# A recurrence on one core: stacked value operand, bonus added on VectorE, context stores issued by ScalarE

## The chip, the cores and the metric

The kernel runs on one core of a Trainium2 chip. The time is that of one execution on the device, in microseconds (us); the number given is the median of several runs. A core has TensorE (PE, matmuls, with its weight loads shown as PEld), VectorE (DVE), ScalarE (ACT), GpSimd (POOL) and SyncE (SP, which here only issues transfers). Each engine works through its own instructions in their written order, and they wait for each other by semaphores.

## What is computed

Two layers follow each other. The first takes 16 sequences of 100 tokens with 512 channels (32 heads of 16) through a time-mixing block whose core is a recurrence, and then a channel-mixing block. The second lets the result attend, with 16 heads, to a context of 361 rows a sequence, and ends in an MLP. The recurrence and its surroundings are:

```python
def step(s, inp):
    k_l, v_l, w_l, r_l = inp
    a = k_l[..., :, None] * v_l[..., None, :]
    out = jnp.einsum('bhs,bhst->bht', r_l, faaaa * a + s)
    s_new = a + w_l[..., None] * s
    return (s_new, out)
_, outs = jax.lax.scan(step, s0, seq)
# then: group norm of y, times silu gate, @ Wo.T, residual; channel mixing:
rr = sigmoid(xr2 @ fWr.T); kk = square(relu(xk2 @ fWk.T)); x = x + rr * (kk @ fWv.T)
# second layer: keys and values of the context and of x
kv = (concatenate([ctx, x], axis=1) @ kv_w + kv_b)
```

The part `faaaa * a` is called the bonus: it is v times the sum over a head of r * k * faaaa.

## The kernel before

The stages are: normalisation and the projections k, v, r, w, g (loops over four groups of 400 tokens); the recurrence; channel mixing, in which group g is worked on beside the opening of group g+1; attention; MLP. Projections are made in fp32r: each operand is split into a high part (a ScalarE copy to fp32r) and a low part (raw minus high, on VectorE or GpSimd), and `exact` (L729 to L731) makes three matmuls of them.

**The recurrence** goes through 16 tiles T (group and block of 128 channels, 400 tokens), each of four units U = 4T + q, each unit in two halves h. Of one half unit the order of work is: TensorE spreads the values of two heads' rows over 128 partitions into two PSUM banks (`spread_values`, L817 the high part, L818 the low part on top); ScalarE writes the start states into them (`start_states`, L1276); VectorE multiplies by k (`outer`, L1732) and scans over the tokens (`scan`, L1741) into one of four ring buffers. GpSimd then weighs the whole unit by r (L1609, "weighting"), and three units later TensorE sums the heads (`sum_states`, L829) into bank 4. With the fourth unit it adds the bonus by four more matmuls with a unit matrix (L833). The bonus comes from a product on GpSimd (`rk`, L1566), a matmul (`sum_bonus`, L840), a ScalarE copy (L1291) and a second product on GpSimd (L1583). ScalarE copies the finished y out of bank 4 (L1284).

**The context work** is put between the spreads. In tile T TensorE makes keys and values of context T-1 in eight slots, one after each half unit: four key chunks of 12 matmuls (slots 0 to 3) and three value chunks of 12 (slots 4 to 7), in banks 6 and 7 in turn. ScalarE copies each chunk out (`keep_ctx_keys`, L1310, into four `k_out`; `keep_ctx_values`, L1319, into two `v_out`), and SyncE issues the stores. Context 15 is made in the opening of the channel mixing, before group 0 is mixed (`channel_mixing(None, 0)`). ScalarE splits the next context in unit 1 (`split_ctx`, L1303), and GpSimd makes its low part in unit 2 (`low_ctx`, L1575). The values for the next tile are split by ScalarE in unit 0 (L1298), their low part is made by GpSimd in unit 1 (`low_v`, L1570).

**Around group 0 of the channel mixing** the weights w_o, w_fr, w_fk, w_fv and w_q are loaded and split. Their low parts are made by VectorE (`low_off`, L1753), w_fv's in the opening, w_q's behind the y_lo operations of group 1 (L1788). The projection by w_fv stands behind the back-spreading of group 1's norms (L918). The means of a group are L905, the variance of the second norm L936.

## Time and profile before

| | us |
|---|---|
| median of 3 runs (1819.69 to 1822.68) | 1821.67 |
| the profiled execution, own time | 1822.12 |
| its span in the profile | 1820.3 |
| TensorE busy in the span | 1661.3 (91%) |
| VectorE busy | 1050.2 (58%) |
| ScalarE busy | 708.8 (39%) |
| GpSimd busy | 519.7 (29%) |
| the recurrence, first spread to last y copy | 340.8 to 784.8 |

The chain of work that ended last lies to 78% on TensorE and to 9% on VectorE. Shares over the whole span say little about one stage; the rows further down are read stage by stage. Matmuls are pipelined, so the distance between the starts of two groups is what TensorE needs for the first of them. A bracket behind a row is the idle time of its engine just before it and who ended it; "issue" stands where the profile shows nobody.

### The profile page before, as it was taken

The numbers are of one execution on the slowest core, as the hardware profiler recorded it, in microseconds if no ns is written. First come the engines' busy times: TensorE is split into PE (matmuls) and PEld (weight loads), VectorE is DVE, ScalarE is ACT, GpSimd is POOL, SyncE is SP. The second block draws the span as 40 slices with busy tenths as digits, with TensorE's granted clock in tenths as the row PEclk, the third lists the DMA queues.
The fourth block names the chain that finished last, engine by engine and source line by source line (L and its number), as shares of the span: only waits on it lengthen the run. The fifth ranks groups of instructions, "written<-read, shape, count | busy, mean of one in ns | idle before, by whom it ended". The sixth has DMA issues, their size and how long they took to land.

```text
span 1820.3 us, 26815 instructions
## 1 busy us (share of the span) xinstructions
PE 1661.3 (91%) x10608; PEld 1294.9 (71%) x10608; DVE 1050.2 (58%) x1788; ACT 708.8 (39%) x1487; POOL 519.7 (29%) x262
## 2 busy tenths in 40 slices
PE   4799999689999999989898978999999879999998
PEld 2678788466666666656787766766766658898998
DVE  3826535467887888855655543777878634322221
ACT  2343442422322223324333244788787722221211
POOL 0504404387777777710000011011000001111121
PEclk7698898799999999989989988999999879999999
DMA  4020220823343343222202025534443440202010
GB/s 164 18 91 37 73 87 29 311 85 110 115 142 110 114 142 99 88 96 95 77 21 84 20 90 143 129 113 113 110 120 99 154 153 1 72 1 72 0 36 19
DMA packets 115042, 165.27 MB, mean 91 GB/s; under 512 B 25072, under 2 KB 95344, under 8 KB 114928
## 3 DMA queue, kind: packets, MB, share of 16 engines
q1 hardware_dynamic: 113120, 162.07, 27.9%
q8 instruction: 79, 1.29, 0.3%
q10 hardware_dynamic: 1808, 1.62, 0.3%
q14 instruction: 35, 0.29, 0.0%
HBM read 106.78 MB, written 56.89 MB: 90 GB/s over the span
## 4 chain that ended last, share of the span: by engine, by line
PE 78%; DVE 9%; issue 5%; ACT 3%; DMA 2%; POOL 2%; SPq 0%; DVEq 0%; POOLq 0%; ACTq 0%
PE ps_all L729 19%; PE ps_all L731 17%; PE ps_all L730 17%; PE ps_all L1053 3%; PE ps_all L1042 3%; PE ps_all L1128 3%; PE ps_all L829 3%; PE ps_all L817 2%; PE ps_all L1069 2%; DVE masked_s L1890 2%; PE ps_all L818 1%; PE ps_all L760 1%; DVE mixed_lo L1682 1%; ACT probs L1459 1%; DMA res_in<-x_mid 1%
## 5 line engine op out<-in xcount | busy, mean ns | idle before, releaser
L1609 POOL TENSOR_TENSOR ring<-ring,rec_in 128x1600 f32<-128x1600 f32 x64 | 232.8, 3637 | 104.0 <-DVE ring L1741 104.0
L1741 DVE TENSOR_TENSOR_SCAN ring<-rec_in,ps_all 128x400 f32<-128x400 f32 x256 | 238.8, 974 | 8.5
L1459 ACT ACTIVATE probs<-masked_s,row_min 100x472 f32<-100x472 f32 x256 | 174.3, 682 | 61.7 <-DVE row_min L1890 60.5
L1890 DVE CUSTOM_DVE_ANT_0 masked_s<-ps_all,mask_r 100x472 f32<-100x472 f32 x256 | 155.4, 645 | 63.3 <-PE ps_all L1042 63.3
L1732 DVE TENSOR_TENSOR ps_all<-rec_in,ps_all 128x792 f32<-128x792 f32 x128 | 124.6, 973 | 109.4 <-ACT ps_all L1276 109.4
L1644 POOL TENSOR_TENSOR hid_hi<-hid,one 128x400 fp32r<-128x400 f32 x64 | 54.7, 855 | 354.2 <-ACT hid L1528 354.2
L1958 DVE TENSOR_TENSOR hid_lo<-hid,hid_hi 128x400 fp32r<-128x400 f32 x64 | 36.8, 575 | 200.2 <-POOL hid_hi L1644 200.2
L1528 ACT ACTIVATE hid<-ps_all,vec 128x400 f32<-128x400 f32 x64 | 38.1, 596 | 258.2 <-PE ps_all L731 258.2
L1558 POOL TENSOR_TENSOR mixed_raw<-mixed_raw,ext 128x1600 f32<-128x1600 f32 x16 | 68.0, 4282 | 211.5 <-DVE mixed_raw L1695 211.5
L1053 PE MATMUL ps_all<-heads_sb,probs 100*124 100x100 f32 x1024 | 111.9, 252 | 7.4 <-ACT pT L1465 4.9
L1053 PEld LDWEIGHTS ps_all<-heads_sb,probs 100*124 100x124 f32 x1024 | 96.9, 139 | 22.5 <-issue 11.2
L729 PE MATMUL ps_all<-mid_hi,w_hi 128*128 128x400 f32 x256 | 90.4, 353 | 12.0 <-DVE mid_lo L1949 9.3
L729 PE MATMUL ps_all<-ctx_hi,w_ck_hi 128*128 128x364 f32 x256 | 92.9, 363 | 6.9 <-POOL w_ck_lo L1579 6.5
L1615 POOL TENSOR_TENSOR kk_raw<-kk_raw 128x400 f32<-128x400 f32 x16 | 14.2, 900 | 277.8 <-ACT kk_raw L1387 277.8
L730 PE MATMUL ps_all<-mid_hi,w_lo 128*128 128x400 f32 x256 | 88.9, 347 | 0.0
L731 PE MATMUL ps_all<-mid_lo,w_hi 128*128 128x400 f32 x256 | 88.6, 346 | 0.0
L730 PE MATMUL ps_all<-hid_hi,w_lo 128*128 128x400 f32 x256 | 88.0, 344 | 0.0
L731 PE MATMUL ps_all<-hid_lo,w_hi 128*128 128x400 f32 x256 | 87.9, 343 | 0.0
L729 PE MATMUL ps_all<-hid_hi,w_hi 128*128 128x400 f32 x256 | 87.9, 343 | 0.0
L731 PE MATMUL ps_all<-ctx_lo,w_ck_hi 128*128 128x364 f32 x256 | 85.5, 334 | 0.0
L730 PE MATMUL ps_all<-ctx_hi,w_ck_lo 128*128 128x364 f32 x256 | 85.5, 334 | 0.0
L729 PE MATMUL ps_all<-w_cv_hi,ctx_hi 128*124 128x512 f32 (+1 forms) x192 | 82.3, 429 | 0.0
(286 smaller groups left out, 4131.8 us busy)
## 6 DMA issues: line engine op xcount, KB each, us to landing
rec_mid<-rec_out SPq DMA_DIRECT2D x16, 800.0 KB, 3.6
rec_in<-rec_mid SPq DMA_DIRECT2D x16, 800.0 KB, 4.5
v_mid<-v_out SPq DMA_DIRECT2D x48, 248.0 KB
val_sb<-v_mid SPq DMA_DIRECT2D x16, 744.0 KB
k_mid<-k_out SPq DMA_DIRECT2D x64, 182.0 KB, 3.4
key_sb<-k_mid SPq DMA_DIRECT2D x16, 728.0 KB, 5.5
ctx_raw<-ctxT SPq DMA_DIRECT2D x16, 722.0 KB, 8.2
w_raw<-w_mlp SPq DMA_DIRECT2D x8, 1024.0 KB, 10.6
```

The costliest lines, as they stand in the source:

```text
L729: mm(ps, weights[0], moving[0], start=first, stop=False)
L730: mm(ps, weights[1], moving[0], start=False, stop=False)
L731: return mm(ps, weights[0], moving[1], start=False, stop=last)
L829: last = mm(bank[4][32 * i:32 * i + 32, 0:GT], window[:, col:col + 32], ring[X % RING][:, i, :], start=q == 0, stop=False)
L1053: done = nc.tensor.transpose(bank[4 + a % 2][0:KT_W, k * LEN:(k + 1) * LEN], src[0:LEN, k * KT_W:(k + 1) * KT_W], ident[0:LEN, 0:LEN])
L1459: af(probs[M % 2 * 4 + a][0:LEN, 0:KEYS], masked_s[a][0:LEN, :], ACT.Exp, bias=row_min[0:LEN, M % 2, a:a + 1], scale=-1.0, accum_out=row_s ...
L1558: tt(m, m, ext[:, :, :, 1:LEN + 1], ALU.add).then_inc(mixed_ready.sem, 1)
L1609: tt(ring[U % RING], ring[U % RING], spread(rec_in[T % CT][:, 2, :], 1, 4), ALU.mult).then_inc(weighed.sem, 1)
L1644: tt(hid_hi[f % 4], hid[f % 4], one.broadcast_to([P, GT]), ALU.mult).then_inc(hid_hi_set.sem, 1)
L1732: v.tensor_tensor(vals, spread(by_seq(rec_in[ct][:, 0, :])[:, :, 0:LEN - 1], 1, 2), vals, ALU.mult).then_inc(outer_ready.sem, 1)
L1741: last = v.tensor_tensor_scan(ring[U % RING][:, i, :], w, bank[i][:, 0:GT], 0.0, ALU.mult, ALU.add)
L1890: v.tensor_tensor_reduce(masked_s[a][0:LEN, :], bank[a][0:LEN, 0:KEYS], mask_r[s % 2][0:LEN, :], 1.0, MASKED, ALU.add, ALU.min, accum_out= ...
```

## The change

Names: v_dup holds the values twice, once for the high and once for the low part; `sign` is 1 or -1 and `is_low` 0 or 1 by groups of 32 partitions.

1. The values are loaded by four transfers a tile into v_dup, on which rows 0 to 31 and 32 to 63 (and 64 to 95, 96 to 127) hold the same values. ScalarE makes v_hi (plus or minus the rounded value) and v_low (zero or the value) in unit 1, GpSimd adds them in unit 3 into v_pair, whose rows are then the high part, or the low part. A spread is one matmul over 64 rows a bank instead of two over 32.
2. The bonus is multiplied by v on VectorE straight from PSUM and added to the sum there, on VectorE too. L833 and the ScalarE copies of y and bonus are gone, and GpSimd's second product.
3. ScalarE issues the context stores itself, each a slot later; v_out has three buffers. It splits the next context in unit 2 instead of unit 1.
4. Tile 15 has no context work. Contexts 14 and 15 are made in the opening of the channel mixing. Since the context's buffers now lie where w_fv was, w_fv and w_q are loaded behind the last context store; w_fv's low part is made in the step of group 0, just ahead of w_q's.

```diff
             def spread_values(U, h):
-                for i in (2 * h, 2 * h + 1):
-                    rows_i = slice(32 * i, 32 * i + 32)
-                    mm(bank[i][:, 0:GT], pick_r[rows_i, q, :], v_hi2[T % 2][rows_i, :], start=True, stop=False)
-                    last = mm(bank[i][:, 0:GT], pick_r[rows_i, q, :], v_lo2[T % 2][rows_i, :], start=False, stop=True)
+                for j in range(2):
+                    rows_j = slice(64 * j, 64 * j + 64)
+                    last = mm(bank[2 * h + j][:, 0:GT], pick_r[rows_j, q, :], v_pair[T % 2][rows_j, h, :], start=True, stop=True)
...
             def sum_states(X):
-                if q == 3:
-                    pe.wait_ge(bonus_ready.sem, T + 1)
-                    for i in range(4):
-                        last = mm(bank[4][32 * i:32 * i + 32, 0:GT], ident[:, 32 * i:32 * i + 32], bonus, start=False, stop=True)
...
-                        if U >= QUADS:
+                        if QUADS <= U < ALL_UNITS - QUADS:
                             context(U // QUADS - 1, U % QUADS * HALF + h)
...
+            def high_v(T):
+                act.wait_ge(v_in.sem, 16 * 4 * (T + 1))
+                if T > 0:
+                    act.wait_ge(v_lo_set.sem, T)
+                af(v_hi[:, :, 1:GT], v_dup, ACT.Copy, scale=sign).then_inc(v_hi_set.sem, 1)
+                af(v_low[:, :, 1:GT], v_dup, ACT.Copy, scale=is_low).then_inc(v_hi_set.sem, 1)
...
+            def store_ctx(s, i):
+                act.wait_ge(ctx_kept.sem, ctx_kept.at(s, i + 1))
+                if i < CT:
+                    act.dma_start(k_mid[s, :, i, :], k_out[i]).then_inc(ck_stored.sem, 16)
+                else:
+                    act.dma_start(v_mid[s, :, i - CT, :], v_out[i - CT][0:KT_W, :]).then_inc(cv_stored[i - CT].sem, 16)
...
-                    if q == 0 and T + 1 < TILES:
+                    if q == 1 and T + 1 < TILES:
                         high_v(T + 1)
-                    if q == 1:
+                    if q == 2:
                         split_ctx(T)
...
+            def pair_v(T):
+                pool.wait_ge(v_hi_set.sem, v_hi_set.at(T))
+                if T >= 2:
+                    pool.wait_ge(vals_full.sem, vals_full.at(QUADS * (T - 1) - 1))
+                tt(v_pair[T % 2], v_low, v_hi.bitcast(F32), ALU.add).then_inc(v_lo_set.sem, 1)
...
-                if q == 1 and T + 1 < TILES:
-                    low_v(T + 1)
                 if q == 2:
                     low_ctx(T)
-                if q == 3:
-                    bonus_values(T)
+                if q == 3 and T + 1 < TILES:
+                    pair_v(T + 1)
...
+            def add_bonus(T):
+                v.tensor_tensor(y_out[:, T % 2, :], bank[4][:, 0:GT], bonus, ALU.add).then_inc(y_ready.sem, 1)
+            def weigh_bonus(T):
+                v.tensor_tensor(bonus, bank[5][:, 0:GT], rec_in[T % CT][:, 1, :], ALU.mult).then_inc(bonus_ready.sem, 1)
...
+            sp.wait_ge(ck_stored.sem, 16 * CT * SEQS)
             for n in range(3):
-                store_ctx_values(SEQS - 1, n)
+                sp.wait_ge(cv_stored[n].sem, 16 * SEQS)
+            sp.dma_start(w_off_s[3][2], rows(w_off[3])).then_inc(weights_in[3].sem, 16)
             sp.dma_start(w_off_s[4][2], rows(w_q)).then_inc(weights_in[4].sem, 16)
...
                 if g == 0:
+                    low_off(3)
                     low_off(4)
```

The first place is GpSimd in tile 1 of the recurrence, from the weighting of unit 0 (ring is the state buffer that is weighed) to the weighting of unit 3. Before:

```order
L1609 TENSOR_TENSOR ring_152<-ring_152,rec_in_145 128x1600 [waits scanned]
L1570 TENSOR_TENSOR v_lo_0_162<-rec_in_146,v_hi_0_160 128x399 [waits v_hi_set]
L1609 TENSOR_TENSOR ring_153<-ring_153,rec_in_145 128x1600 [waits scanned]
L1575 TENSOR_TENSOR ctx_lo<-ctx_raw,ctx_hi 128x4x361 [waits h_hi_set]
L1609 TENSOR_TENSOR ring_154<-ring_154,rec_in_145 128x1600 [waits scanned]
L1583 TENSOR_TENSOR bonus<-bonus,rec_in_145 128x400 [waits bonus_out]
L1609 TENSOR_TENSOR ring_155<-ring_155,rec_in_145 128x1600 [waits scanned]
```

And GpSimd in the same tile of the changed kernel:

```order
L1635 TENSOR_TENSOR ring_155<-ring_155,rec_in_147 128x1600 [waits scanned]
L1635 TENSOR_TENSOR ring_156<-ring_156,rec_in_147 128x1600 [waits scanned]
L1605 TENSOR_TENSOR ctx_lo<-ctx_raw,ctx_hi 128x4x361 [waits h_hi_set]
L1635 TENSOR_TENSOR ring_157<-ring_157,rec_in_147 128x1600 [waits scanned]
L1600 TENSOR_TENSOR v_pair_164<-v_low,v_hi 128x800 [waits vals_full,v_hi_set]
L1635 TENSOR_TENSOR ring_158<-ring_158,rec_in_147 128x1600 [waits scanned]
```

The operation on the next tile's values moved from behind the first weighting to behind the third, after the context's low part, and the bonus product is gone.

The second place is VectorE in the step of group 0 of the channel mixing, where it gates group 1 (y_raw), makes y_lo and goes on to rr, the product with the fv projection. Before:

```order
L1785 SCALAR_TENSOR_TENSOR y_raw<-y_raw,vec,gate 128x400 [waits y_scaled] x3
L1788 TENSOR_TENSOR y_lo<-y_raw,y_hi 128x400 [waits y_hi_set] x4
L1753 TENSOR_TENSOR w_q_lo<-w_q_raw,w_q_hi 128x2048 [waits kvrg_hi]
L1797 TENSOR_TENSOR rr<-ps_all,rr 128x400 [waits rr_ready,r2_0_full]
L1797 TENSOR_TENSOR rr<-ps_all,rr 128x400 [waits rr_ready,r2_1_full]
```

And VectorE there in the changed kernel:

```order
L1835 SCALAR_TENSOR_TENSOR y_raw<-y_raw,vec,gate 128x400 [waits y_scaled] x3
L1838 TENSOR_TENSOR y_lo<-y_raw,y_hi 128x400 [waits y_hi_set] x4
L1803 TENSOR_TENSOR w_fv_lo<-w_fv_raw,w_fv_hi 128x2048 [waits kvrg_hi]
L1803 TENSOR_TENSOR w_q_lo<-w_q_raw,w_q_hi 128x2048 [waits kvrg_hi]
L1848 TENSOR_TENSOR rr<-ps_all,rr 128x400 [waits rr_ready,r2_0_full]
```

The low part of w_fv came here from the opening; TensorE waits for it before the fv projection.

## Rows read from the trace of the kernel before

**Rows 1.** Table of stretches: stretch, length, busy time of each engine, granted clock, DMA.

```profile
560.82:588.14 27.32, 27.31 (x162) 17.72 (x158) 22.19 (x25) 7.71 (x19) 20.61 (x8) 1.00 0.39 123
341.40:361.50 20.10, 9.34 (x34) 3.72 (x35) 19.46 (x22) 6.92 (x13) 13.18 (x10) 0.50 0.98 360
751.40:784.80 33.40, 30.12 (x194) 18.59 (x190) 22.70 (x25) 10.33 (x21) 23.38 (x8) 1.00 0.35 110
839.70:843.10 3.40, 3.40 (x6) 1.33 (x4) 3.33 (x7) 1.61 (x3) 0.00 (x0) 0.50 0.69 173
```

**Rows 2.** Timeline, TensorE, tile 8: start, length, engine, line, operation, tiles, [idle before].

```profile
560.82 0.45 PE L817 MATMUL ps_all<-v_hi,pick_r 32*128 32x400 f32 x2
561.11 0.34 PE L818 MATMUL ps_all<-v_lo,pick_r 32*128 32x400 f32 x2
...
577.29 0.45 PE L817 MATMUL ps_all<-v_hi,pick_r 32*128 32x400 f32 x2
...
580.17 0.88 PE L829 MATMUL ps_all<-ring,heads_sb 128*32 128x400 f32 x8
...
581.65 0.45 PE L817 MATMUL ps_all<-v_hi,pick_r 32*128 32x400 f32 x2
...
587.34 0.88 PE L829 MATMUL ps_all<-ring,heads_sb 128*32 128x400 f32 x8
588.15 0.45 PE L817 MATMUL ps_all<-v_hi,pick_r 32*128 32x400 f32 x2
```

**Rows 3.** Timeline, VectorE, first half unit of tile 8.

```profile
564.22 0.99 DVE L1732 TENSOR_TENSOR ps_all<-rec_in,ps_all 128x792 f32<-128x792 f32 x1 [3.01 <-ACT ps_all L1276]
565.31 1.86 DVE L1741 TENSOR_TENSOR_SCAN ring<-rec_in,ps_all 128x400 f32<-128x400 f32 x2
```

**Rows 4.** Timeline, ScalarE: the last transfer issue at the start, split and value copy.

```profile
5.49 0.45 ACTq L1186 DMA_DIRECT2D heads_back_sb<-heads_back  x1
...
573.34 1.40 ACT L1303 ACTIVATE ctx_hi<-ctx_raw 128x1444 fp32r<-128x1444 f32 x1
...
578.93 0.60 ACT L1319 ACTIVATE v_out<-ps_all 124x512 f32<-124x512 f32 x1 [0.79 <-PE ps_all L731]
```

**Rows 5.** Timeline, GpSimd, tile 8.

```profile
573.63 0.89 POOL L1570 TENSOR_TENSOR v_lo<-rec_in,v_hi 128x399 fp32r<-128x399 f32 x1
...
579.26 3.29 POOL L1575 TENSOR_TENSOR ctx_lo<-ctx_raw,ctx_hi 128x1444 fp32r<-128x1444 f32 x1
582.50 3.64 POOL L1609 TENSOR_TENSOR ring<-ring,rec_in 128x1600 f32<-128x1600 f32 x1
586.09 1.05 POOL L1583 TENSOR_TENSOR bonus<-bonus,rec_in 128x400 f32<-128x400 f32 x1
```

**Rows 6.** Timeline, TensorE, first spread of the recurrence.

```profile
340.76 0.46 PE L817 MATMUL ps_all<-v_hi,pick_r 32*128 32x400 f32 x4 [3.91 <-POOL v_lo L1570]
```

**Rows 7.** Timeline, TensorE, after three waits, and stretch 809.0 to 815.8.

```profile
782.64 0.88 PE L829 MATMUL ps_all<-ring,heads_sb 128*32 128x400 f32 x8 [2.67 <-POOL ring L1609]
...
810.04 0.67 PE L729 MATMUL ps_all<-y_hi,w_o_hi 128*128 128x400 f32 x1 [3.19 <-issue]
...
1551.22 0.45 PE L729 MATMUL ps_all<-mid_hi,w_hi 128*128 128x400 f32 x1 [2.62 <-DVE w_lo L1932]
...
809.00:815.80 6.80, 5.76 (x17) 5.75 (x18) 3.72 (x4) 0.15 (x1) 0.00 (x0) 0.50 0.00 0
```

**Rows 8.** Timeline, TensorE, opening of the channel mixing.

```profile
831.31 0.70 PE L729 MATMUL ps_all<-w_cv_hi,ctx_hi 128*124 128x512 f32 x1
...
839.36 3.95 PE L905 MATMUL ps_all<-y_raw,heads_sb 128*128 128x400 f32 x6 [2.02 <-issue]
844.26 0.45 PE L729 MATMUL ps_all<-xr_hi,w_fr_hi 128*128 128x400 f32 x1 [0.95 <-DVE xr_lo L1827]
```

**Rows 9.** Timeline, TensorE and VectorE, step of group 0.

```profile
870.17 0.50 PE L729 MATMUL ps_all<-kk_hi,w_fv_hi 128*128 128x400 f32 x1
...
874.95 2.29 DVE L1753 TENSOR_TENSOR w_q_lo<-w_q_raw,w_q_hi 128x2048 fp32r<-128x2048 f32 x1
```

More of the change, by code:

```diff
@@ L179, in rwkv_perceiver @@
         eps = sb("eps", [P, 2])
-        one = sb("one", [P, 1])
+        one, sign, is_low = (sb(n, [P, 1]) for n in ("one", "sign", "is_low"))
         std = sb("std", [P, GT])
@@ L227, in rwkv_perceiver @@
         w_off_at = mem.word
-        w_off_s = [mem.split(f"w_{n}", [P, CT, C]) for n in ("o", "fr", "fk", "fv")]
-        w_q_at = mem.word
-        w_off_s.append(mem.split("w_q", [P, CT, C]))
+        w_off_s = [mem.split(f"w_{n}", [P, CT, C]) for n in ("o", "fr", "fk")]
+        w_fv_at = mem.word
+        w_off_s += [mem.split(f"w_{n}", [P, CT, C]) for n in ("fv", "q")]
         mem.at(phase_at)
@@ L520, in _, with load_values @@
             sp.wait_ge(v_ready.sem, v_ready.at(GROUPS - 1))
-            for ct in range(CT):
+            def load_values(T):
+                g, ct = divmod(T, CT)
+                if T > 0:
+                    sp.wait_ge(v_lo_set.sem, T)
+                src = rec_mid[1, ct, :, g * GT:(g + 1) * GT - 1].rearrange("(h p r) n -> p r h n", h=HALF, p=2)
+                for p in range(2):
+                    for d in range(2):
+                        row = 64 * p + 32 * d
+                        sp.dma_start(v_dup[row:row + 32], src[p]).then_inc(v_in.sem, 16)
+            load_tile(0, 0)
+            load_values(0)
+            for ct in range(1, CT):
                 load_tile(0, ct)
@@ L628, in _ @@
             sp.wait_ge(ck_stored.sem, 16 * CT * SEQS)
-            for p in range(2):
-                sp.wait_ge(cv_stored[p].sem, 16 * (2 - p) * SEQS)
+            for n in range(3):
+                sp.wait_ge(cv_stored[n].sem, 16 * SEQS)
             def load_q(s):
@@ L986, in channel_mixing @@
                 if g is None:
-                    for i in (1, 2):
+                    for m in range(CT):
+                        ctx_keys(SEQS - 1, m)
+                    for i in range(3):
                         ctx_values(SEQS - 1, i, (0, 1, 2, 3))
@@ L1326, in _ @@
             high_v(0)
-            for U in range(ALL_UNITS + SUM_LAG):
+            for U in range(ALL_UNITS):
                 T, q = divmod(U, QUADS)
@@ L1380, in channel_mixing @@
                 if g is None:
-                    for m in range(CT):
-                        keep_ctx_keys(SEQS - 1, m)
+                    for m in (1, 2, 3):
+                        put_ctx_keys(SEQS - 2, m)
                 if g is not None:
```

184 lines of the change are left out of this document (100 added, 84 removed).

## The prediction

> **What bounds the kernel now.** I read the stretch table of tile 8 first [rows 1]. From the first value spread of tile 8 to the first of tile 9 (560.82 to 588.15) TensorE is busy 27.31 of 27.32 us at full clock; VectorE is busy 22.2, ScalarE 7.7, GpSimd 20.6. The TensorE timeline [rows 2] shows no wait in it, so TensorE sets the tile. VectorE does wait, 3.01 us for ScalarE [rows 3], which had itself waited for a store of `v_out`; that wait is real, but TensorE runs on meanwhile, so curing it is worth nothing while TensorE is the bound. The recurrence has 16 such tiles, 13 of them (2 to 14) like this one. Tile 0 has no context work and is set by VectorE, about 2.8 us a half unit, with the clock at 0.50 [rows 1].
>
> **What the change takes from TensorE.** A spread is two waves of matmuls, the first starting at 560.82 and the second at 561.11 [rows 2]. With high and low part stacked in one 64-row operand one wave is left, which saves about 0.28 a half unit, 2.25 a tile. The sum with the bonus takes 580.17 to 581.65, 1.48; a sum without it 587.34 to 588.15, 0.81 [rows 2]. So the removed bonus matmuls save 0.67. TensorE's own work falls to 27.32 - 2.25 - 0.67 = 24.4 us.
>
> **What it puts on the others.** VectorE gets two 128x400 operations a tile. The nearest row is its product over 128x792, 0.99 [rows 3]: half of it, 0.5, from below, the whole from above; I take 0.55, since they have half its columns. VectorE then has 8 x 2.83 (a product and two scans) + 1.1 = 23.7 a tile, still under 24.4; with the upper bound 24.6, as much as TensorE. ScalarE gets one extra split and seven DMA issues a tile. The nearest row is a ScalarE issue of 0.45 at the kernel's start [rows 4]; 3.2 us more on an engine that is busy 7.7 of 27.3 fits in its idle time, and no issue stands between the second half of unit 2 and the context split. The lost cover would cost at most 0.5 a half unit. The stores themselves move the same bytes. The Trainium skill (DMA: Bandwidth & Descriptors, "Issuing engines are not separate DMA queues") says that another issuing engine saves only the sequencer's time; by it, too, this part is worth nothing on its own.
>
> **Where the stall goes.** GpSimd works strictly in its written order, and that order changes. Before, the low part of the next tile's values stood in unit 1 and took 0.89, ready at 574.5, some 13.6 us before its use [rows 5]. Now the stacked sum stands in unit 3, behind the context's low part and the weighting of unit 2; and the context's low part waits for ScalarE's split, which moved from unit 1 to unit 2, behind the first value copy. TensorE's first spread of the next tile waits for that stacked sum. I add this path from the spread at 577.29 (unit 2, second half):
> - to the start of the value copy, 578.93 [rows 4], less one wave: 1.36
> - the copy, 0.50 until the next ScalarE operation can start (0.60 long [rows 4])
> - the split, 1.40 [rows 4], and a handover of 0.05
> - context's low part, 579.26 to 582.50: 3.24; weighting of unit 2, to 586.09: 3.59 [rows 5]
> - the stacked sum. 399 elements took 0.89 and 1444 took 3.29 [rows 5], 2.30 ns an element, so 800 elements take 1.81. From below the cost is 0.89 if length did not count, from above 2.12 by the rate of the bonus product (1.05 for 400)
> - handover to TensorE, 0.15.
>
> Together 12.1 us. TensorE itself needs, from the same spread to the next tile, 588.15 - 577.29 = 10.86, less three waves and the bonus: 9.35. So it stands idle 2.75 us at each tile boundary. From the first spread to 577.29 it needs 16.47 less five waves, 15.07. The tile is then 15.07 + 12.1 = 27.2 us: the gain of 2.9 is taken back by a new wait of 2.75, and the tile is 0.15 shorter. With the bounds of the stacked sum the tile is 26.3 to 27.5.
>
> **The clock.** The new wait brings another cost. In tiles 2 to 14 TensorE has no wait of this size before. Elsewhere the trace has five waits of 2.5 to 3.2 us at full clock, from 782.64 to 1551.22 [rows 7]. After 782.64 and 1551.22 the clock held (the sum at 782.64 lasts 0.88 as at 580.17). After the other three, that at 810.04 among them, it fell to 0.50 (1.2 GHz), for 6.8 us each; from 810.04 to 815.8 that costs half of 5.8, 2.9 us of work. Three of five times 2.9 to 3.1 is 1.8 a boundary; falls half as long are in the trace too (839.7 to 843.1 [rows 1]), so I take 1.5, with 0 and 3.0 as ends. The loss falls on the 15.07, thus on the path: 13 x 1.5 = 19.5 us. The Trainium skill (TensorE: Matmul & The Clock Gate, "HAM oscillation — how this bites in real kernels") describes a loop in which the wait of every iteration lets the next one start cold. By that rule every boundary falls, a rival below; two of five rows speak against it.
>
> **Start and end of the stage.** The first spread waited for `v_lo` until 340.76 [rows 6]. Now two ScalarE copies of about 0.86 stand for one of 0.52, and 1.81 for 0.89 on GpSimd: 2.1 later. In tiles 0 and 1 the same GpSimd operations stand ahead of the first context chunk, with the sums 0.9 longer each, while TensorE saves 2.9 in tile 1 only to wait for the next stacked sum: net +2.8 for both with the start. The 13 full tiles give -2.0. Tile 15 has no context work now: 33.4 us from first spread to the end [rows 1] become 0.7 + 8 x 2.83 + 1.1 + 3.64 (last weighting) + 0.1 + 0.88 + 0.1 + 0.55 = 29.7, so -3.7. Recurrence without clock: -2.9.
>
> **Behind the recurrence.** Two contexts instead of one are computed in the opening of the channel mixing. Context 14 takes 4 key chunks of 2.2 and 3 value chunks of 2.8, 17.3 us. Part of it fills waits: two of its key chunks stand where one stood, the y_hi copies no longer wait for two chunks at half clock, and the first projection loses its cold start. Against this the stage starts with the clock at 0.50, as tile 0 shows for such a light tile [rows 1]. Up to the variance matmuls I take this as even. Between the variance matmuls and the first projection of group 0 now stand 7 chunks (17.3) where 2 stood (831.31 to 837.34, 6.0). From there to the projection at 844.26 are 6.9 us, in which only the means of group 1 stand, 3.95 long at half clock and some 1.7 at full [rows 8]; 5.2 is slack. So 17.3 - 6.0 - 5.2 = +6; with the part before it that I took as even, 0 to 10.
>
> Then `w_fv`: its load waits for all context stores, and its low part moves on VectorE behind the y_lo operations of group 1, ahead of `w_q`'s. Before, TensorE began the fv projection at 870.17; the first weight part that VectorE makes behind those y_lo operations ends at 874.95 + 2.29 = 877.24 [rows 9], and now that part is `w_fv`'s. Now TensorE has to wait for it: +7.1, nothing beside it.
>
> **The sum.** 1822.1 (the profiled execution, 0.4 above the median) - 2.9 + 19.5 + 6 + 7.1 = 1851.8; against the median, 1851.
>
> **The rivals.**
> - *The clock holds at the boundaries.* For it: two of five waits. 1822.1 - 2.9 + 6 + 7.1 = 1832, between 1827 and 1838.
> - *It falls at every boundary* for 6.8 us: 13 x 3.0 = 39 in place of 19.5, 1871.
> - *The GpSimd path is hidden, and the kernel is faster.* The point that decides is the path of 12.1 from the second spread of unit 2: if it is under 9.35, the tile is TensorE's 24.4. For it: 3.24 and 3.59 are the only large terms and both are taken beside a busy VectorE. Against it: no order of waits lets either overlap. Price: 13 x -2.9 = -38, so 1822.1 - 38 + 2.8 - 3.7 + 6 + 7.1 = 1796.
> - *The two costs behind the recurrence vanish* (context 14 and `w_fv` fit into waits) while the clock holds: 1819, no change.
>
> **How the numbers follow.** Forecast, clock falls at part of the boundaries, 0.42 (1838 to 1865); at all of them 0.12; clock holds 0.23; no change 0.08; hidden path 0.15. The measurement tells about 0.2% (3.6 us) from no change. Slower 0.77, same 0.08, faster 0.15. A range of 1826 to 1872 holds the first three; it leaves out the faster case and part of the unchanged one.
>
> **What would show each step.** In the profile after: the first spread of each tile (now of `v_pair`) with a wait on the GpSimd sum of about 2.75, 14 times; tile starts 27.2 us apart where the clock is 1.00 and up to 3 us more where it is not; spreads with one wave; GpSimd's stacked sum at 1.8; VectorE waiting at tile starts no longer for `v_out` but for the spread; 17 us of context matmuls before the projection of group 0; a TensorE wait of about 7 on `w_fv_lo`. I am wrong if tile starts are 24.5 apart, if the stacked sum ends before TensorE's last sum of the tile, or if the wait is there and the clock stays at 1.00.

## The result and the profile after

The changed kernel takes 1854.17 us (median of 5 runs, 1853.08 to 1860.16), beside 1821.02 us for the kernel before (median of 5, 1818.08 to 1822.68). The ratio is 1.0192, with a 95% interval of 1.0177 to 1.0207: the change costs 33 us. The profiled execution took 1853.34 us, with a span of 1851.4 us, 31.1 more than before. The forecast was 1851.

First the table of stretches of the changed kernel (columns as in [rows 1]): a tile at full clock, a tile with a short fall of the clock, one with a longer fall, the 13 tiles 2 to 14 together, and tile 15 up to the first mean product behind the recurrence.

```profile
428.69:456.36 27.67, 25.19 (x134) 16.59 (x134) 23.35 (x26) 8.16 (x18) 20.57 (x8) 1.00 0.44 134
571.15:600.25 29.10, 26.59 (x135) 17.83 (x135) 23.44 (x26) 8.15 (x18) 20.55 (x8) 0.94 0.42 129
540.69:571.15 30.46, 27.98 (x134) 18.91 (x134) 23.45 (x26) 8.27 (x18) 20.50 (x8) 0.89 0.39 121
401.13:776.12 374.99, 342.52 (x1744) 228.09 (x1744) 304.50 (x338) 111.89 (x237) 267.09 (x92) 0.95 0.43 135
776.12:806.86 30.74, 17.21 (x74) 4.30 (x74) 23.71 (x27) 2.78 (x9) 21.89 (x7) 0.50 0.18 58
```

The same 13 tiles in the kernel before:

```profile
397.00:751.41 354.41, 353.79 (x2059) 229.77 (x2055) 289.19 (x313) 106.01 (x250) 268.19 (x104) 1.00 0.38 118
```

Read the first number behind the length, TensorE's busy time. Before, it fills the tiles: 353.79 of 354.41 us. After, even the tile at full clock has 2.5 us in which TensorE does nothing (25.19 of 27.67), and the 13 tiles are 20.6 us longer. The tiles' first spreads start 27.6 us apart four times (tiles 2 to 5), then about 29.1 seven times (28.95 to 29.16) and 30.5 twice (tiles 6 to 14). So tiles 2 to 5, each behind such a wait, ran at full clock, and all nine later ones had a fall.

TensorE's timeline at tile 8 shows where the 2.5 us are, and what a single wave (one pass of matmuls over different rows at the same time) costs:

```profile
588.08 0.45 PE L828 MATMUL ps_all<-v_pair,pick_r 64*128 64x400 f32 x2
588.45 0.49 PE L740 MATMUL ps_all<-w_cv_hi,ctx_hi 128*124 128x512 f32 x1
...
600.25 0.45 PE L828 MATMUL ps_all<-v_pair,pick_r 64*128 64x400 f32 x2 [2.51 <-POOL v_pair L1600]
```

In the kernel before, the same spread, two waves at that time, was followed by the next product after 0.57 us:

```profile
577.29 0.45 PE L817 MATMUL ps_all<-v_hi,pick_r 32*128 32x400 f32 x2
577.58 0.35 PE L818 MATMUL ps_all<-v_lo,pick_r 32*128 32x400 f32 x2
577.86 0.51 PE L729 MATMUL ps_all<-w_cv_hi,ctx_hi 128*124 128x512 f32 x1
```

Now it is 0.37 (588.08 to 588.45). The removed wave was worth 0.20 us and not the 0.28 between the starts of two waves.

ScalarE and GpSimd ahead of that wait, which answer to [rows 4, 5]. The split stands behind the value copy and takes 1.40 us; GpSimd idles 2.76 us for it, and then works without a gap up to the pair that TensorE waits for.

```profile
589.51 0.60 ACT L1317 ACTIVATE v_out<-ps_all 124x512 f32<-124x512 f32 x1 [0.76 <-PE ps_all L742]
590.00 1.40 ACT L1302 ACTIVATE ctx_hi<-ctx_raw 128x1444 fp32r<-128x1444 f32 x1
```

```profile
591.48 3.31 POOL L1605 TENSOR_TENSOR ctx_lo<-ctx_raw,ctx_hi 128x1444 fp32r<-128x1444 f32 x1 [2.76 <-ACT ctx_hi L1302]
594.75 3.62 POOL L1635 TENSOR_TENSOR ring<-ring,rec_in 128x1600 f32<-128x1600 f32 x1
598.33 1.87 POOL L1600 TENSOR_TENSOR v_pair<-v_low,v_hi 128x800 fp32r<-128x800 f32 x1
```

The start of the recurrence, its end and the channel mixing behind it, on TensorE; these answer to [rows 6, 8, 9]:

```profile
342.76 1.04 PE L828 MATMUL ps_all<-v_pair,pick_r 64*128 64x400 f32 x4 [6.23 <-POOL v_pair L1600]
...
806.86 1.70 PE L911 MATMUL ps_all<-y_raw,heads_sb 128*128 128x400 f32 x2 [0.70 <-DVE y_out L1779]
...
869.18 2.25 PE L911 MATMUL ps_all<-y_raw,heads_sb 128*128 128x400 f32 x6 [1.07 <-issue]
870.96 0.65 PE L740 MATMUL ps_all<-xr_hi,w_fr_hi 128*128 128x400 f32 x1
...
906.81 0.67 PE L740 MATMUL ps_all<-kk_hi,w_fv_hi 128*128 128x400 f32 x1 [7.09 <-issue]
```

And VectorE's low part of `w_fv`, whose end at 906.71 releases that last product although the view names no engine:

```profile
904.43 2.28 DVE L1803 TENSOR_TENSOR w_fv_lo<-w_fv_raw,w_fv_hi 128x2048 fp32r<-128x2048 f32 x1
906.63 2.28 DVE L1803 TENSOR_TENSOR w_q_lo<-w_q_raw,w_q_hi 128x2048 fp32r<-128x2048 f32 x1
```

Against the kernel before, the end of the recurrence is 22.05 us later (784.81 to 806.86), the first projection of group 0 26.7 (844.26 to 870.96), the first product with `w_fv` 36.6 (870.17 to 906.81). At the end of the span it is 31.1. Of the 5.5 us that come back, 4.7 do so in the last group of the channel mixing, where the same work ran in a stretch with a higher mean clock, 0.90 against 0.82 (from the group's first projection to the first product with `w_kk`, before and after).

```profile
1053.07:1105.86 52.79, 43.37 (x192) 42.24 (x193) 17.83 (x23) 18.23 (x25) 8.14 (x5) 0.82 0.20 71
```

```profile
1090.51:1138.62 48.11, 38.69 (x192) 37.64 (x192) 17.74 (x23) 18.23 (x25) 8.13 (x5) 0.90 0.22 79
```

### The profile page after: what moved, and what is told of

Its sections match the earlier page's. It is cut to its first block, busy times and chain, and to the rows that moved or that the text cites. A ratio compares the mean times of both kernels' runs of the same rounds, so it can differ in the third digit from the quotient of the medians.

```text
span 1851.4 us, 26137 instructions
## 1 busy us (share of the span) xinstructions
PE 1638.4 (88%) x10224; PEld 1282.7 (69%) x10224; DVE 1069.5 (58%) x1828; ACT 716.4 (39%) x1471; POOL 518.2 (28%) x245
## 4 chain that ended last, share of the span: by engine, by line
PE 71%; DVE 9%; issue 6%; POOL 6%; ACT 4%; DMA 3%; SPq 0%; DVEq 0%; ACTq 0%; POOLq 0%
PE ps_all L740 18%; PE ps_all L741 16%; PE ps_all L742 16%; POOL ring L1635 3%; PE ps_all L1065 3%; PE ps_all L1054 3%; PE ps_all L1140 2%; PE ps_all L828 2%; PE ps_all L1081 2%; PE ps_all L839 2%; POOL v_pair L1600 2%; DVE masked_s L1940 2%; DVE ring L1770 1%; PE ps_all L771 1%; DVE mixed_lo L1711 1%
## 5 line engine op out<-in xcount | busy, mean ns | idle before, releaser
L828 PE MATMUL ps_all<-v_pair,pick_r 64*128 64x400 f32 x256 | 64.1, 500 | 65.0 <-POOL v_pair L1600 45.4
L828 PEld LDWEIGHTS ps_all<-v_pair,pick_r 64*128 64x128 f32 x256 | 26.6, 207 | 129.5 <-POOL v_pair L1600 50.7
L740 PE MATMUL ps_all<-ctx_hi,w_ck_hi 128*128 128x364 f32 x256 | 98.7, 386 | 3.8 <-POOL w_ck_lo L1609 3.8
L1309 ACT ACTIVATE k_out<-ps_all,vec 128x364 f32<-128x364 f32 x64 | 36.1, 564 | 141.3 <-PE ps_all L742 140.9
L741 PE MATMUL ps_all<-ctx_hi,w_ck_lo 128*128 128x364 f32 x256 | 90.6, 354 | 0.0
L742 PE MATMUL ps_all<-ctx_lo,w_ck_hi 128*128 128x364 f32 x256 | 90.2, 352 | 0.0
```

The source lines that it names most:

```text
L740: mm(ps, weights[0], moving[0], start=first, stop=False)
L741: mm(ps, weights[1], moving[0], start=False, stop=False)
L742: return mm(ps, weights[0], moving[1], start=False, stop=last)
L828: last = mm(bank[2 * h + j][:, 0:GT], pick_r[rows_j, q, :], v_pair[T % 2][rows_j, h, :], start=True, stop=True)
```

## The experiments

The theory: GpSimd's order (context's low part, weighting, pair) sets a wait of 2.5 us at every tile's start, and that wait lets the clock fall; two smaller costs lie behind the recurrence. The rivals: the wait would only change its name; the clock falls for another reason; another engine sets the tile. The table gives medians. The kernel before was measured beside each group of runs, so runs of different groups are compared by their ratios.

| run | edit | us | before | ratio (95% interval) |
|---|---|---|---|---|
| e1_order | pair in unit 2, low part in unit 3 | 1818.92 | 1818.36 | 1.0003 (0.9988 to 1.0017) |
| e2_split | context split in unit 1 | 1834.38 | 1818.36 | 1.0085 (1.0058 to 1.0112) |
| e3_fill | idle time filled with products | 1839.72 | 1818.36 | 1.0106 (1.0080 to 1.0133) |
| e4_wfv | `w_fv` low part earlier | 1854.23 | 1818.36 | 1.0190 (1.0164 to 1.0216) |
| e5_units | pair, then low part, both in unit 2 | 1803.97 | 1821.04 | 0.9909 (0.9880 to 0.9939) |
| e6_units_wfv | e5 and e4 | 1800.78 | 1821.04 | 0.9896 (0.9874 to 0.9919) |
| e7_ctx14 | e6, context 14 in tile 15 | 1797.40 | 1821.04 | 0.9876 (0.9843 to 0.9909) |
| e8_bonus | before, bonus on VectorE alone | 1808.98 | 1821.04 | 0.9933 (0.9910 to 0.9956) |
| e9_sp | e7, stores on SyncE's queue | 1799.50 | 1816.40 | 0.9905 (0.9883 to 0.9927) |
| e10_final | e7, two low parts moved | 1796.48 | 1816.40 | 0.9893 (0.9869 to 0.9916) |
| e11_ck | e7, only `w_ck`'s low part moved | 1794.41 | 1817.23 | 0.9864 (0.9843 to 0.9885) |

**e1_order: is it GpSimd's order?**

```diff
-                if q == 2:
+                if q == 2 and T + 1 < TILES:
+                    pair_v(T + 1)
+                if q == 3:
                     low_ctx(T)
-                if q == 3 and T + 1 < TILES:
-                    pair_v(T + 1)
```

> GpSimd sums the pair of tile T + 1 in unit 2 and makes the context's low part in unit 3; nothing else differs from the changed kernel. Theory 1, GpSimd's row of low part (3.31 us), weighting (3.62) and pair (1.87) sets TensorE's wait of 2.43 to 2.52 us at each tile's first spread, and the wait lets the clock fall: the pair is then made some 9 us earlier, the wait on it is gone at the 14 boundaries (14 x 2.5 = 35 us) and with it the falls of the clock (tiles 2 to 14 last 375.3 us, 13 x 27.6 = 358.8 without them: 16.5 us); tiles of 25.1 to 25.9 us, 1803 to 1814 us in all, with at most 0.8 us of a new wait for the low part at a tile's first context product, since it now ends one weighting later. Theory 2, the wait only changes its name: 2 us or more stand in front of the first context product, tile 27 us or more, clock still falling, 1845 to 1854 us. Theory 3, the clock falls for another reason than the wait: about 1819 us with the granted clock still 0.5 for 3.4 us in most tiles.

Measured: 1818.92 us, 35 less than the changed kernel. GpSimd and TensorE around the start of tile 9:

```profile
572.69 1.91 POOL L1600 TENSOR_TENSOR v_pair<-v_low,v_hi 128x800 fp32r<-128x800 f32 x1
576.02 3.65 POOL L1635 TENSOR_TENSOR ring<-ring,rec_in 128x1600 f32<-128x1600 f32 x1 [1.42 <-DVE ring L1770]
579.63 3.27 POOL L1605 TENSOR_TENSOR ctx_lo<-ctx_raw,ctx_hi 128x1444 fp32r<-128x1444 f32 x1
```

```profile
581.67 0.45 PE L828 MATMUL ps_all<-v_pair,pick_r 64*128 64x400 f32 x2
582.96 0.44 PE L740 MATMUL ps_all<-ctx_hi,w_ck_hi 128*128 128x364 f32 x1 [0.83 <-POOL ctx_lo L1605]
```

The pair is ready at 574.6, 7 us before its use, and its wait is gone. In its place the first context product waits 0.8 us for the low part, which was one of the two ends expected. Twelve of the 13 full tiles last 25.9 to 26.2 us, at full clock. The time is 5 us above the upper end of theory 1's band. Of that, 3 us are in one place, the last full tile, which took 29.0 us:

```profile
714.62 0.44 PE L740 MATMUL ps_all<-ctx_hi,w_ck_hi 128*128 128x364 f32 x1 [2.43 <-POOL ctx_lo L1605]
...
711.74:740.78 29.04, 26.61 (x134) 17.83 (x134) 24.96 (x28) 9.85 (x19) 22.21 (x8) 0.94 0.30 97
```

In the tile before it ScalarE's copy of `w_fr` (1.91 us) stood ahead of a half unit's start states. VectorE's scans, the weighting of unit 2 and the low part behind it all came 1.9 us later than in tile 12. TensorE then waited 2.43 us in place of 0.8, and the clock fell (0.94 over the tile, in the second line). GpSimd's order is the cause of the wait at the pair; the twelve waits of 0.8 us did not bring the clock down, the one of 2.43 us did.

**e2_split: is it the late split?**

```diff
                     if q == 1 and T + 1 < TILES:
                         high_v(T + 1)
-                    if q == 2:
+                    if q == 1:
                         split_ctx(T)
```

> ScalarE splits the context in unit 1, right behind the two products of the values, and not in unit 2; GpSimd's order is as in the changed kernel. Theory 1, GpSimd's row starts late because the high part does (it idles 2.76 us before the low part): the low part then starts right behind the weighting of unit 1, 2.76 us earlier, the weighting of unit 2 starts at its scan's end or the low part's, and the pair ends 2.5 to 2.9 us earlier: the wait of 2.5 us is 0 to 0.4 us, the clock holds in most tiles, tile 25.1 to 25.5 us, 1803 to 1812 us. Theory 2, the length of GpSimd's own row counts and not its start (scans of unit 2 hold the weighting back): the wait falls by 1 us or less, tile 26.6 us or more, 1835 us or more.

Measured: 1834.38 us, between the two. At ten of the 14 boundaries the wait is now 1.1 to 1.4 us, where it was 2.5. GpSimd ahead of tile 9:

```profile
582.18 3.30 POOL L1605 TENSOR_TENSOR ctx_lo<-ctx_raw,ctx_hi 128x1444 fp32r<-128x1444 f32 x1
586.83 3.65 POOL L1635 TENSOR_TENSOR ring<-ring,rec_in 128x1600 f32<-128x1600 f32 x1 [1.35 <-DVE ring L1770]
590.43 1.89 POOL L1600 TENSOR_TENSOR v_pair<-v_low,v_hi 128x800 fp32r<-128x800 f32 x1
```

The low part now starts right behind unit 1's weighting, but the weighting of unit 2 then waits 1.35 us for VectorE's scan. So the path has a second start, the scan, and from there it is still 1.1 us or more longer than TensorE's own work. Theory 2 had named this wait for the scan, but with a smaller fall of the wait (1 us or less) and a time of 1835 us or more. In tiles 4 and 5 the split also came before its data and ScalarE stood 3.4 us for the transfer of the context, with all its later work behind it:

```profile
469.18 1.42 ACT L1302 ACTIVATE ctx_hi<-ctx_raw 128x1444 fp32r<-128x1444 f32 x1 [3.41 <-DMA ctx_raw<-ctxT]
```

These tiles took 29.8 us. Moving the split takes away about half of the wait, and moving the pair (e1) takes away all of it. The clock fell in tiles 4, 6 and 14 (0.94 each), behind waits of 2.42, 2.01 and 2.02 us; no fall followed the waits of 1.1 to 1.4 us, and none followed one of 2.46 us in tile 5.

**e3_fill: what does the clock cost by itself?**

```diff
                 if q == 0 and h == 0:
+                    if 2 <= T:
+                        pe.wait_ge(bonus_ready.sem, T)
+                        for _ in range(12):
+                            mm(bank[5][:, 0:GT], w_ctx[0][0][:, 0, 0:P], w_ctx[0][0][:, 0, 0:GT], start=True, stop=True)
                     pe.wait_ge(v_lo_set.sem, T + 1)
```

> Ahead of the wait for the stacked pair TensorE makes 12 products of 400 columns (0.18 us each, 2.2 us) whose results nobody reads, from tile 2 on; GpSimd is as in the changed kernel, so that the tile cannot get shorter, only the idle time is filled. Theory 1, it is the idle time of 2.5 us that lets the clock fall at 9 of 13 boundaries: every full tile lasts 27.5 to 27.8 us at a granted clock of 1.00, and the time falls by 14 to 17 us, to 1837 to 1840 us. Theory 2, the falls come from the mix of work in the tile and not from this gap: tiles of 29.1 and 30.5 us stay, 1852 to 1858 us.

Measured: 1839.72 us. The same 13 tiles, and the filled wait on TensorE:

```profile
401.95:762.30 360.35, 357.83 (x1899) 242.46 (x1900) 303.55 (x338) 111.41 (x237) 268.28 (x92) 1.00 0.45 140
```

```profile
565.67 2.44 PE L826 MATMUL ps_all<-w_ck_hi 128*128 128x400 f32 x12
568.28 0.45 PE L832 MATMUL ps_all<-v_pair,pick_r 64*128 64x400 f32 x2 [0.17 <-POOL v_pair L1604]
```

All 13 tiles last 27.7 us at a granted clock of 1.00, where the changed kernel has nine of 29.0 to 30.5. GpSimd is as late as before, and the time falls by 14.4 us. That splits the cost: 14.6 us of the 13 tiles (374.99 - 360.35) come from the clock, the rest from the wait itself. Theory 2 does not hold: the tile's own work is all still there.

**e4_wfv: the wait behind the recurrence.**

```diff
+                if g == 0:
+                    low_off(3)
                 if n is not None:
                     for ct in range(CT):
                         ps = r1.take(dve, n, ("yback", ct))
...
                 if g == 0:
-                    low_off(3)
                     low_off(4)
```

> VectorE makes the low part of w_fv ahead of the normalised values of group 1, and not behind them; nothing else differs from the changed kernel. Theory 1, w_fv's low part (904.43 to 906.71 us, 7.09 us of TensorE's wait) is late because of its place on VectorE: it then stands at 891.3 to 893.6 us, the first product with w_fv starts 3 to 7 us earlier, and the time falls by as much or a little less, to 1847 to 1852 us. Theory 2, the group's time is set by the chain through VectorE and the wait is given back behind it: less than 2 us of gain, 1853 to 1855 us.

Measured: 1854.23 us, no difference in the time, as theory 2 had it. In the trace there is one: from the first mean product of group 1 to its second mean took 53.03 us (873.55 to 926.58) against 58.81 (869.18 to 927.99) in the changed kernel.

```profile
873.55:926.58 53.03, 46.96 (x217) 40.22 (x217) 27.04 (x36) 18.20 (x26) 3.99 (x4) 0.90 0.18 64
```

But that group began 4.4 us later: 1.7 us lie ahead of the recurrence, the rest in it, where the clock began to fall two tiles earlier than in the changed kernel's trace. With a time that moves by several us from the clock alone, this run does not decide between the theories; e5 and e6, with a steady clock, do so better.

**e5_units: GpSimd's row in the order in which it is needed.**

```diff
                 if q == 2:
+                    if T + 1 < TILES:
+                        pair_v(T + 1)
                     low_ctx(T)
-                if q == 3 and T + 1 < TILES:
-                    pair_v(T + 1)
```

> GpSimd sums the pair of tile T + 1 and then makes the context's low part, both in unit 2 ahead of its weighting; ScalarE's order is as in the changed kernel. Theory 1, after the run with the low part in unit 3 a tile was 25.96 to 26.01 us because TensorE waits 0.80 to 0.84 us for the low part at each first context product, and nothing else stands in the way: with the low part 3 to 4 us earlier the wait is gone, a tile is TensorE's own 25.1 to 25.2 us at full clock, and the time is 1818.9 - 13 x 0.83 - 1.6 (the one wait of 2.43 us) = 1806.5 us, 1804 to 1809. Theory 2, GpSimd's row (20.7 us of work a tile) or VectorE's (23.4) becomes the bound, as the weighting of unit 2 now starts 2.6 us later: tiles of 25.7 us or more and 1813 us or more.

Measured: 1803.97 us, the ratio 0.9909, 0.9% faster than the kernel before. GpSimd's row, and TensorE with the 13 tiles:

```profile
565.90 1.91 POOL L1600 TENSOR_TENSOR v_pair<-v_low,v_hi 128x800 fp32r<-128x800 f32 x1
568.70 3.31 POOL L1605 TENSOR_TENSOR ctx_lo<-ctx_raw,ctx_hi 128x1444 fp32r<-128x1444 f32 x1 [0.89 <-ACT ctx_hi L1302]
571.96 3.64 POOL L1635 TENSOR_TENSOR ring<-ring,rec_in 128x1600 f32<-128x1600 f32 x1
```

```profile
399.23:725.70 326.47, 326.37 (x1746) 215.12 (x1742) 301.70 (x339) 111.33 (x237) 268.40 (x92) 1.00 0.49 153
```

TensorE is busy 326.37 of 326.47 us; a tile is 25.1 us, its own work. The weighting starts later than in e1 and nobody waits for it. Moving one GpSimd operation by one unit takes 48.5 us out of the 13 tiles (374.99 to 326.47).

**e6_units_wfv: w_fv with a steady clock.** The edit is e5's and e4's together.

> As the run with both of GpSimd's operations in unit 2, and VectorE makes w_fv's low part ahead of the values of group 1. The two differ in the second alone. Theory 1, w_fv's wait of 7.1 us has its price, which in the run of this edit alone was covered by two clock falls more in its recurrence (there the second mean of group 1 came 53.0 us after the group's first mean product, against 58.8 us in the changed kernel): with a steady clock it shows as 4 to 6 us less than its neighbour, 1801 to 1803 us. Theory 2, it is all given back behind the group: within 1.5 us of its neighbour.

Measured: 1800.78 us, 3.2 less than its neighbour (6 runs against 4, ranges 1797.59 to 1803.52 and 1801.05 to 1805.75). In the traces, from the first mean product behind the recurrence to the second mean of group 1, it is 115.3 us (754.87 to 870.18) against 121.2 (756.35 to 877.55), so 5.9 there. Theory 1 holds for the place; its size in the time, 4 to 6 expected, is a little over 3, and as the ranges overlap it is the trace that shows the gain. TensorE still waits, now 5.40 us ahead of the second spread of the deviation, since the low part delays `y_raw`.

**e7_ctx14: context 14 back in tile 15.** TensorE's loop, ScalarE's copies and stores and the opening's order are those of the kernel before for contexts 14 and 15, on top of e6.

```diff
-                        if QUADS <= U < ALL_UNITS - QUADS:
+                        if QUADS <= U < ALL_UNITS:
                             context(U // QUADS - 1, U % QUADS * HALF + h)
```

> As the run before it, and the products, evictions and stores of context 14 stand in tile 15 again, those of context 15 in the places of the kernel before. Theory 1, a tile 15 without context products leaves TensorE at half clock and is paced by VectorE, and the opening grows by 4.6 us: with context 14 in it tile 15 runs at full clock in 25 to 27 us in place of 27.4 to 30.7 up to the last unit, the opening falls to the 59.4 us of the kernel before, and the time falls by 3 to 8 us, to 1794 to 1800 us. Theory 2, the 22 us of TensorE's work were free in the opening and are not free in tile 15: 1802 to 1806 us, equal or slower than its neighbour.

Measured: 1797.40 us, ratio 0.9876. Tile 15 with its tail, and the opening up to the first mean of group 1, in e6 and then in e7:

```profile
724.26:754.87 30.61, 16.15 (x78) 4.04 (x74) 24.66 (x29) 2.77 (x9) 23.16 (x8) 0.60 0.25 76
754.87:817.20 62.33, 59.66 (x257) 46.58 (x257) 37.41 (x50) 22.42 (x39) 0.00 (x0) 0.95 0.35 111
```

```profile
724.97:756.29 31.32, 27.71 (x162) 17.17 (x159) 24.88 (x29) 6.57 (x16) 23.56 (x8) 0.98 0.35 115
756.29:813.40 57.11, 47.89 (x172) 34.87 (x173) 29.18 (x35) 14.35 (x24) 0.00 (x0) 0.86 0.26 85
```

TensorE has 11.6 us more busy time in tile 15, and the tile grows by only 0.7: TensorE's work does not set it, with or without the context. VectorE does, which works up to its last scan with one gap of 1.12 us in e7 and none in e6, and behind it the last weighting, for which TensorE waits 2.93 us in e7. The opening shrinks by 5.2. I had expected tile 15 to get shorter at the full clock; it did not, since its clock was no part of its path. The time is 3.4 us less, as theory 1 had it, but the ranges of the two runs overlap (1792.28 to 1800.67); the trace, too, has 4.5 us (5.2 less 0.7).

**e8_bonus: one part of the change alone.** In the kernel before, TensorE's bonus products, ScalarE's two copies and GpSimd's product go, and VectorE gets the two operations.

```diff
-                    last = mm(bank[4][32 * i:32 * i + 32, 0:GT], window[:, col:col + 32], ring[X % RING][:, i, :], start=q == 0, stop=False)
-                if q == 3:
-                    pe.wait_ge(bonus_ready.sem, T + 1)
-                    for i in range(4):
-                        last = mm(bank[4][32 * i:32 * i + 32, 0:GT], ident[:, 32 * i:32 * i + 32], bonus, start=False, stop=True)
+                    last = mm(bank[4][32 * i:32 * i + 32, 0:GT], window[:, col:col + 32], ring[X % RING][:, i, :], start=q == 0, stop=q == 3)
```

> The kernel before with one part of the change alone: VectorE adds the bonus and makes its product, ScalarE's two copies, GpSimd's product and TensorE's four products of the bonus are gone; the values are spread in two waves as before. Theory 1, TensorE is the bound of a full tile in the kernel before: a tile falls by the 0.67 us of the bonus to 26.6 to 26.7 us and the time by 14 x 0.67 = 9.4 us, to 1808 to 1811 us where the kernel before has 1818 to 1821. Theory 2, the two products on VectorE (1.1 us, between the scans of unit 2 and 3) hold back the next spread: 1817 us or more.

Measured: 1808.98 us, 12.1 less than before.

```profile
399.10:746.13 347.03, 345.50 (x1954) 226.36 (x1950) 301.63 (x339) 95.30 (x224) 255.13 (x91) 1.00 0.39 121
```

A tile falls from 27.26 (354.41 / 13) to 26.69 us, by 0.57. With e5 at 25.11 the stacking is worth the other 1.58, 0.20 a half unit. This part alone makes a faster kernel; all of the change's cost came with the other parts. But not all of the 12.1 us is the bonus: in the trace 6.3 are there at the end of the recurrence (784.81 to 778.48), and 5.5 come from the attention stage, which the edit does not touch and which ran at a clock of 0.98 in place of 0.95 (359.6 us for 365.1). Why it did is open, and that the time lies in theory 1's band is in part luck.

**e9_sp: the stores back on SyncE's queue.** On top of e7, SyncE issues the seven stores of a context again, and ScalarE none.

> As the run with context 14 in tile 15, but the seven stores of a context go out on SyncE's queue again, as in the kernel before: keys, then the tile's y, then values. Theory 1, the stores are worth nothing by themselves (ScalarE is busy 8.2 of 25.1 us a tile, their issues of 0.25 to 0.35 us lie in its idle time; on SyncE the next values are loaded some 8 us later and still in time for their products in unit 1): tiles of 25.1 us, 1795 to 1800 us. Theory 2, the values' loads stand behind stores that wait for the last eviction of a tile, and the pair comes late: a wait on the pair at the boundaries, tiles of 26 us or more, 1808 us or more.

Measured: 1799.50 us; the interval of its ratio (0.9883 to 0.9927) overlaps that of e7. A stretch of one tile's length (548 to 573 us) shows TensorE busy for the whole 25.00 us. The queue of the stores is worth nothing that these runs can tell, as the prediction had it.

**e10_final and e11_ck: two more low parts.** On top of e7. The first moves both low parts, the second leaves `w_fv`'s on VectorE. The edit for `w_ck`'s, which both have:

```diff
-                if U in (3, 4):
-                    low_ctx_w(U - 3)
+                if U == 4:
+                    low_ctx_w(1)
...
+                if U == 2:
+                    dve.wait_ge(kv_w_hi.sem, 1)
+                    v.tensor_tensor(w_ctx[0][1], w_ctx[0][2], w_ctx[0][0].bitcast(F32), ALU.subtract).then_inc(kv_w_lo.sem, 1)
```

> As the run with context 14 in tile 15, with two low parts on the engine that has time for them: w_ck's on VectorE in tile 0 behind unit 2 (in place of GpSimd's 4.51 us in unit 3), w_fv's on GpSimd behind the first group's squares (in place of VectorE's 2.28 us ahead of the values of group 1). Theory 1, both waits are set by the place of the low part: TensorE's 6.93 us ahead of the first context product fall to 2 to 3, and the 5.40 us ahead of the second spread of the deviation to 3.2: 1797.4 - 4.5 - 2.2 = 1791 us, 1788 to 1794. Theory 2, VectorE sets tile 0 and gives its 2.3 us back, and GpSimd's low part (4.5 us) is as late as VectorE's was: 1795 us or more.

> As the run with context 14 in tile 15, with w_ck's low part on VectorE and w_fv's left on VectorE. In the run with both parts moved, tiles 0 and 1 together lasted 53.75 us against 55.67, and VectorE's last kk_lo took 4.61 us against 0.57 beside GpSimd's 4.82. Theory 1, the two engines hold each other up where both work on operands that neither has in PSUM, so that the first part is worth the 2 us and the second cost what it saved: tiles 0 and 1 in 53.5 to 54 us, every kk_lo of group 0 at 0.6 to 1.0 us, the wait ahead of the second spread of the deviation 5.40 again (7.23 with GpSimd's part), 1793 to 1797 us. Theory 2, the 4.61 us come from something else in the opening: a kk_lo of over 4 us stands here too.

Measured: 1796.48 us (0.9893) and 1794.41 us (0.9864). The first is outside the 1788 to 1794 of its theory 1 and where its theory 2 had it. Beside GpSimd's low part of `w_fv`, VectorE's last `kk_lo` lasts eight times as long; in e11, where GpSimd is idle, it does not. GpSimd and VectorE in e10:

```profile
837.50 4.82 POOL L1629 TENSOR_TENSOR w_fv_lo<-w_fv_raw,w_fv_hi 128x2048 fp32r<-128x2048 f32 x1
```

```profile
838.14 4.61 DVE L1812 TENSOR_TENSOR kk_lo<-kk_raw,kk_hi 128x400 fp32r<-128x400 f32 x1 [0.17 <-ACT kk_hi L1406]
```

The same operation of VectorE in e11:

```profile
841.25 0.58 DVE L1809 TENSOR_TENSOR kk_lo<-kk_raw,kk_hi 128x400 fp32r<-128x400 f32 x1 [0.17 <-ACT kk_hi L1406]
```

So the move of `w_fv`'s part was worth nothing: the wait ahead of the second spread of the deviation is 7.23 us instead of 5.40. The move of `w_ck`'s part shortens tiles 0 and 1 from 55.9 (342.58 to 398.5 in e7) to 52.8 us (344.24 to 397.0 in e11), though VectorE and GpSimd hold each other up there too:

```profile
362.52 4.91 DVE L1785 TENSOR_TENSOR w_ck_lo<-w_ck_raw,w_ck_hi 128x2048 fp32r<-128x2048 f32 x1
```

```profile
362.02 3.26 POOL L1590 TENSOR_TENSOR ctx_lo<-ctx_raw,ctx_hi 128x1444 fp32r<-128x1444 f32 x1
365.23 5.62 POOL L1620 TENSOR_TENSOR ring<-ring,rec_in 128x1600 f32<-128x1600 f32 x1
```

VectorE's part takes 4.91 us, where `w_fv`'s of the same size takes 2.29 alone, and GpSimd's weighting behind it 5.62 in place of 3.6. e11 has the lowest ratio of all, 1.4% under the kernel before; its interval overlaps that of e7, so the gain over e7 is shown in tiles 0 and 1 and not in the whole time.

## Why the prediction came out as it did

The forecast of 1851 us was 3.2 under the measured 1854.17, and the measured time lies in its range. Its mechanism was found: a GpSimd path longer than TensorE's own work, a new wait at each boundary, and a clock that falls at part of them. Several terms were missed in size, and their errors partly cancelled.

- **The path from the second spread of unit 2.** Predicted 12.1 us, measured 12.17 (588.08 to 600.25). The pair took 1.87, predicted 1.81. Every link is in the order named.
- **TensorE's own work.** Predicted 24.4 us a tile, measured 25.1 (e5). The step that failed is "which saves about 0.28 a half unit": the distance between two waves' starts is not what is gained when one of them goes. The gain was 0.20, so 1.58 a tile for 2.25. The bonus was 0.57 for 0.67.
- **The wait at the boundary.** Predicted 2.75 us, measured 2.43 to 2.52, since TensorE's own work on that stretch was 9.66 and not 9.35.
- **The full tile at full clock.** Predicted 27.2, measured 27.62. Nearly all of the difference lies ahead of the path (15.07 predicted, 15.45 measured), again five waves of 0.20 for 0.28. 13 tiles give +4.7 us where the sum had -2.0: even at full clock the change made the tile longer (27.26 before), and not shorter as predicted.
- **The clock.** Predicted 19.5 us, measured 15.9 in the trace (374.99 - 13 x 27.62), and 14.6 by e3. A fall cost 1.5 us or 2.8 (tiles of 29.1 and 30.5), and there were nine. "13 x 1.5" had the size of a usual fall right and the number wrong. The Trainium skill (TensorE: Matmul & The Clock Gate, "HAM oscillation — how this bites in real kernels") describes a loop whose waits, about 3 to 5 us each, let every iteration start at the low clock; I had carried that over to every boundary here. The waits here are shorter, 2.5 us, and the trace agrees in part: from tile 6 on the clock fell behind each of them, behind the first four it did not.
- **Start and tiles 0 and 1.** Predicted +2.8, measured +4.1 (2.0 for the first spread, 2.1 for the two tiles).
- **Tile 15.** Predicted -3.7, measured -2.7 (30.74 for 33.40). e6 and e7 show that VectorE and the last weighting set it, without context 14 (30.61 us) and with it (31.32).
- **The opening.** Predicted +6, measured +4.65 (59.45 to 64.10).
- **`w_fv`.** Predicted +7.1, measured +9.9 (870.17 - 844.26 = 25.91 us before, 35.85 after). The wait itself is 7.09, the number predicted. "Nothing beside it" was wrong: TensorE reached the place 2.8 us later, since the second spread of the deviation waited 3.2 us for `y_raw` in place of 1.4, and its work up to there took 25.5 in place of 24.5, in a stretch with a mean clock of 0.92 in place of 1.00; VectorE's part came as much later.
- **What came back.** 4.7 us in the last group, by the clock's own course. The sum had nothing there; this is what offset the terms above. The closeness of the total is partly luck: the 13 tiles at full clock were put 6.6 us too low and `w_fv` 2.8, against 3.6 too much for the clock and the 5.5 us that came back by the end of the span.

The stretch of the `w_fv` term up to the place of its wait, in the kernel before and in the changed one (the first projection of group 0 to the end of TensorE's work ahead of the first `w_fv` product):

```profile
844.26:870.17 25.91, 24.50 (x114) 19.86 (x114) 13.61 (x20) 14.51 (x24) 4.00 (x4) 1.00 0.14 51
```

```profile
870.96:899.70 28.74, 25.54 (x116) 20.14 (x114) 9.25 (x11) 14.34 (x21) 3.99 (x4) 0.92 0.25 86
```

In the trace: +4.1 + 4.7 + 15.9 - 2.7 = +22.0 at the recurrence's end; with +4.65 and +9.9 it is +36.6, and the end of the span has +31.1.

The rivals: "the clock holds" did not happen (0.95 over the 13 tiles); e3 is that case made by hand, and gives 1839.7 where the rival had 1832. "The GpSimd path is hidden" did not happen, but e1 and e5 show that it hung on one operation's place: with the pair in unit 2 the kernel takes 1804, against the 1796 that this rival gave. What the rival had against it, "no order of waits lets either overlap", is true only of the order that was written.

What stays open: why the clock held behind the first four boundaries and then fell behind every one, in the changed kernel and (from tile 4 on) in e4. In the full tiles of the changed kernel, e1 and e2 an idle time of 2.0 to 2.5 us stood ahead of each fall, and filling it ended the falls (e3). What decides between a fall and none behind such a wait is not shown.

## What to carry to other kernels

Before a small operation is moved on an engine that works in order, list what stands ahead of it in the new place and who waits for it: here 6.9 us of low part and weighting stood ahead of a 1.9 us sum, on an engine that was idle a quarter of the time. Order an in-order engine's work by when each result is needed, not by when its input is ready. Count an idle gap on TensorE twice, for its length and for the clock behind it, and price a removed wave by the time to the next other instruction, with and without it.
